# Scan over pairs of states: C rows and part of the B rows come by broadcasting transfers from a small tensor in device memory, and GpSimd computes half of the products du x B in 11 of 16 pairs

## The chip, the cores and the metric

One Trainium2 chip, 8 cores. Each core computes one tile of 128 tokens of one of the two sequences, and a core recomputes all the tokens before its own that it needs; all cores run the same program on different data, with no exchange between them. The metric is the device time in microseconds of the slowest core.

## The reference, cut to what matters

Two decoder layers over x of shape (2, 512, 128). Layer 0 begins with a selective state-space mixer, then cross attention with a silu instead of a softmax over 154 context keys, then a mixture of 8 experts with the top 2. Layer 1 has causal linear attention, softmax cross attention and experts with the top 1. Each part follows a layer norm and is added to the residual. The change lies in the mixer only:

```
x_conv     = silu(conv(x_in) + conv_b)                 # 256 inner channels
ssm_in     = x_conv @ W_xproj.T                        # 1 + 16 + 16 columns
B_ssm, C_ssm = ssm_in[..., 1:17], ssm_in[..., 17:33]   # one row of each per state n
delta      = softplus(dt_raw @ W_dt.T + b_dt)
h[n]       = exp(delta * A[n]) * h[n] + delta * x_conv * B_ssm[n]      # over time, 16 states
y          = sum over n of h[n] * C_ssm[n]
out        = ((y + x_conv * D) * silu(z)) @ W_out.T
```

In the kernel du stands for delta * x_conv, dbu for du times a B row, hst for h, hc for h times a C row, cbc for two C rows spread over all partitions.

## The kernel before, in words

Channels lie on the partitions (128 partitions, DH = 2 halves), tokens along the free dimension. The 512 tokens are done as NB = 2 halves b of S = 256 tokens. The 16 states are done in PAIRS = 8 pairs, so the mixer's loop has 16 steps, p = 0 to 15; p = 8 to 15 belong to b = 1 and start from the last column of the states that p - 8 left. Every engine has its own program in a fixed order, written out by hand, and semaphores tie them together. For a pair p:

- TensorE (L1331 is the helper for every matmul; function `spread`): `rows_b(p)` and `rows_c(p)` spread two B rows and two C rows over 128 partitions by a matmul of a one-hot column (`pickb`) with `parts`, three bfloat16 parts of the rows. B goes to PSUM bank 0 or 6, C to bank 1. `rows_b(p+2)` and `rows_c(p+1)` run in step p. `gather(p-1)` adds the four products hc to y in PSUM with an identity.
- ScalarE: `decay(p, k)` (L1128) writes exp(delta * A[n]) for state k of the pair to PSUM bank 2 or 3, after the scan of state k of p-1. `rows_c(p)` (L1136) copies the C rows from PSUM to cbc, of which there are two buffers. In steps 5 to 15 it also copies results of `soft_unit` (work for layer 1 done early); at p = 10 `variances`, at p = 11 `shifted`, at p = 13 and 14 the first parts of the attention queries.
- VectorE: `enter(p+1)` (L697) makes the products dbu of the next pair in one instruction of 1024 elements, `scan(p, 0)` and `scan(p, 1)` (L711) are two instructions of 256 each. Between them stand, by the step, the preparation of the second half of the tokens (p = 1, 3, 5), `silu_value_rows` (p = 4), `gated(0)` (p = 9), `mixed(0)` and `moments(1, 0)` (p = 10). The last pair's hc (L766) is VectorE's.
- GpSimd: `weigh(p)` (L485; for p = 14 in two parts, L481) makes hc from hst and cbc for p = 0 to 14. Behind `weigh` of some steps stand other instructions in program order: p = 0 masked rows (L419) and `split_keys`; p = 3 `low_keys` (L441), then `large_steps(1)` (L428); p = 8 a product for the attention (L501); p = 10 `norm(1, 0)` (L408) and `norm_shift` (L462, two instructions); p = 13 `less_high_queries` (L448); p = 14 `low_queries` (L455).
- SyncE issues every transfer, in program order, and waits in that order. First the inputs x, then the weight packs (first, inner, mixer with the masks, xatt, soft, moe0, linatt, moe1) without any wait. Then it waits for `low_keys` and issues 32 small transfers that lay the keys into `kz` (L386) and `kz_last` (L387), then 16 that lay the queries into `q_slots` (L391) as their parts come, then the output.

After the loop the attention's first scores (the first matmuls that read q_slots and kz) need the keys' and queries' transfers, and stand in TensorE's program behind `gather(15)`.

Of the kernel before, what the change touches and what calls it, by code (L numbers as in the profile page):

```python
# [83 lines left out]
C_BANK = 1  # L84
# [70 lines left out]
def build(nc, x_d, valid_d, mask_d, maskr_d, pack_d, out_d):  # L155

    with ExitStack() as ctx:
# [48 lines left out]
        cbc = sb("cbc", [P, 2, 2, S])  # L206
# [4 lines left out]
        def room(buffer, at, *shape):  # L211
# [68 lines left out]
            b_psum c_psum da_ready c_ready dbu_ready h_ready hc_ready first_hc_ready last_hc_ready y_added  # L280
# [67 lines left out]

        def weighed(eng, n):
# [17 lines left out]
        def _(sp):  # L367
# [4 lines left out]
            for pk in ("first", "inner", "mixer", "xatt", "soft", "moe0", "linatt", "moe1"):  # L372
                sp.dma_start(w[pk]["all"][:, :], pack_d[pk]).then_inc(s["ld_" + pk], 16)
                if pk == "mixer":
                    sp.dma_start(valid[:, :], valid_d).then_inc(s["ld_valid"], 16)
                    sp.dma_start(mask_i[:, 0, :, :], mask_d).then_inc(s["ld_mask"], 16)
                    sp.dma_start(mask_i[:, 1, :, :], maskr_d).then_inc(s["ld_mask"], 16)


            sp.wait_ge(s["xk_low"], 1)  # L380
            sp.wait_ge(s["kz_zeroed"], 2)
            for slot, (_, k) in enumerate(SLOTS):
                for j in range(2):
# [3 lines left out]
                    sp.dma_start(kz_last[at:at + HD, :, j, :], kparts[rows, k, P:KPAD]).then_inc(s["xk_slots"], 16)  # L387
            for b in range(NB):
# [10 lines left out]
        def _(pool):  # L399
# [70 lines left out]

            def weigh(p):

                pool.wait_ge(s["h_ready"], 2 * p + 2)
                pool.wait_ge(s["c_ready"], p + 1)
# [3 lines left out]
                if p + 2 == NB * PAIRS:  # L478

                    for k in range(2):  # L480
                        nc.gpsimd.tensor_tensor(hc[:, p % 2, k], hst[:, 2 * i + k],  # L481
                                                cbc[:, p % 2, k:k + 1, :].to_broadcast([P, DH, S]),
# [3 lines left out]
                                        cbc[:, p % 2].rearrange("p k (o t) -> p k o t", o=1)  # L486
# [3 lines left out]
            for p in range(NB * PAIRS - 1):  # L490
                weigh(p)
                if p == 0:
                    masked_rows(1)
                    split_keys()
# [51 lines left out]
        def _(dve):  # L546
# [144 lines left out]
            def enter(p):  # L691
# [4 lines left out]
                b = p // PAIRS  # L696
                v.tensor_tensor(dbu[:, p % 2], du[:, b].rearrange("p (o a) t -> p o a t", o=1)  # L697
# [65 lines left out]
            dve.wait_ge(s["c_ready"], NB * PAIRS)  # L763
            dve.wait_ge(s["y_added"], NB * PAIRS - 2)
            for k in range(2):
                v.tensor_tensor(hc[:, 1, k], hst[:, NS - 2 + k], cbc[:, 1, k:k + 1, :].to_broadcast([P, DH, S]),  # L766
# [250 lines left out]
        def _(act):  # L1017
# [30 lines left out]

            def step_abs(b):
# [37 lines left out]
            step_square(0)  # L1087
            step_relu(0)
# [72 lines left out]
            for p in range(NB * PAIRS):  # L1161
# [4 lines left out]
                rows_c(p)  # L1166
                if p == 0:
                    high_part(1)
                    whole_keys()
# [159 lines left out]
        def _(pe):  # L1329
# [59 lines left out]
            def spread(bank, p, row, signal):  # L1389

                for k in range(2):
# [26 lines left out]
            rows_c(0)  # L1418
# [86 lines left out]
            for p in range(NB * PAIRS):  # L1505
# [7 lines left out]
                if p + 1 < NB * PAIRS:  # L1513
                    rows_c(p + 1)
# [18 lines left out]
            def scores(b, g):  # L1533

                if g == 0:
                    pe.wait_ge(s["xk_slots"], 16 * 4 * len(SLOTS))
                    pe.wait_ge(s["xq_slots%d" % b], 16 * len(SLOTS))
                    if b == 0:

                        pe.wait_ge(s["dbu_ready"], NB * PAIRS)  # L1540
                        pe.wait_ge(s["c_ready"], NB * PAIRS)
# [428 lines left out]
```

## Time and profile before

| | us |
|---|---|
| median of 3 runs (205.93 to 207.78) | 207.4 |
| the profiled execution, its own time | 208.59 |
| its span on the slowest core, core 4 | 206.6 |
| spans of the 8 cores | 199.7 to 206.6 |
| busy: TensorE, VectorE, ScalarE, GpSimd | 170.0, 145.5, 102.8, 74.4 |
| TensorE's granted clock, mean of the 8 cores each | 0.917 to 0.949 of 2.4 GHz |

The profile is one execution. Its own time is 2.0 us more than the span (what lies around the first and last instruction) and 1.2 us above the median of the runs. Times in the rows below count from the start of the span. PE is TensorE, PEld its weight load, DVE VectorE, ACT ScalarE, POOL GpSimd, SPq the queue of transfers that SyncE issues.

### The profile page before, as it was taken

How to read it: one execution, taken by the hardware profiler on the slowest of the kernel's cores; microseconds unless marked ns; L12 is line 12 of the kernel's file. 1: busy time of each engine (PE TensorE's matmuls, PEld its weight loads, DVE VectorE, ACT ScalarE, POOL GpSimd, SP SyncE). 2: the span in 40 equal slices, each digit the busy share in tenths (PEclk: the TensorE clock that was granted, in tenths of full speed). 3: DMA queues.
4: the chain of work that ended last, by engine and by line, in shares of the span. 5: the costliest groups of instructions: out<-in, count | busy, mean ns of one | idle time of the engine just before them, and what ended most of it. 6: DMA issues, size and time to landing. Idle time of an engine off the chain costs nothing.

```text
span 206.6 us, 2753 instructions; the slowest of 8 cores (199.7 to 206.6 us)
## 1 busy us (share of the span) xinstructions
PE 170.0 (82%) x895; PEld 105.0 (51%) x898; DVE 145.5 (70%) x327; ACT 102.8 (50%) x253; POOL 74.4 (36%) x71
## 2 busy tenths in 40 slices
PE   7787753987587859999498996996999999995993
PEld 2366531433253435654145742552657976844941
DVE  6658999999999999995964399769510061259335
ACT  2159985846686378893340672056264401047200
POOL 2144065474477567762620168034110000116010
PEclk9889699699999996999969999999579999578799
DMA  6899910000000000120002100000000000000000
GB/s 89 228 359 314 328 79 3 2 0 16 16 16 16 0 0 3 27 52 25 0 3 75 26 2 0 3 2 0 0 0 3 0 3 0 0 0 0 3 0 13
DMA packets 6893, 8.81 MB, mean 43 GB/s; under 512 B 2912, under 2 KB 5728, under 8 KB 6624
## 3 DMA queue, kind: packets, MB, share of 16 engines
q1 hardware_dynamic: 6880, 8.65, 14.6%
q8 instruction: 7, 0.11, 0.2%
q14 instruction: 6, 0.05, 0.1%
HBM read 7.20 MB, written 0.07 MB: 35 GB/s over the span
## 4 chain that ended last, share of the span: by engine, by line
PE 40%; DVE 32%; issue 12%; ACT 8%; DMA 3%; POOL 1%; SPq 1%; POOLq 0%; DVEq 0%; ACTq 0%
PE ps L1331 38%; DVE hst L711 13%; ACT ps L1128 3%; DMA w_inner<-pack_inner 3%; DVE xn L572 2%; DVE dbu L697 1%; PE ps L1339 1%; ACT att L1234 1%; DVE parts L626 1%; DVE relu_u L841 1%; DVE nmx L977 1%; DVE hc L935 1%; DVE nmx L981 1%; POOL rstd L408 1%; DVE oT L869 1%
## 5 line engine op out<-in xcount | busy, mean ns | idle before, releaser
L485 POOL TENSOR_TENSOR hc<-hst,cbc 128x1024 f32<-128x1024 f32 x14 | 33.0, 2358 | 31.3 <-DVE hst L711 31.3
L1331 PE MATMUL ps<-hc,w_first 128*128 128x512 f32 x64 | 33.1, 644 | 4.2 <-POOL hc L485 4.2
L1128 ACT ACTIVATE ps<-delta,acol 128x256 f32<-128x256 f32 x64 | 27.4, 467 | 13.1 <-DVE hst L711 13.0
L408 POOL TENSOR_TENSOR rstd<-veps,mhalf 128x2 f32<-128x2 f32 x10 | 7.4, 736 | 60.4 <-DVE veps L567 58.6
L711 DVE TENSOR_TENSOR_SCAN hst<-ps,hst,dbu 128x256 f32<-128x256 f32 x32 | 21.4, 729 | 0.5 <-issue 0.4
L697 DVE TENSOR_TENSOR dbu<-du,ps 128x1024 f32<-128x1024 f32 x16 | 19.5, 1218 | 1.3
L1331 PE MATMUL ps<-parts,pickb 96*128 96x256 bf16 x64 | 11.6, 286 | 10.2 <-ACT cbc L1136 10.2
L711 DVE TENSOR_TENSOR_SCAN hst<-ps,dbu 128x256 f32<-128x256 f32 x32 | 19.8, 670 | 0.0
L1331 PEld LDWEIGHTS ps<-hc,w_first 128*128 128x128 f32 x64 | 11.6, 196 | 15.7 <-issue 8.9
L1331 PEld LDWEIGHTS ps<-parts,pickb 96*128 96x128 bf16 x64 | 5.8, 104 | 17.3 <-ACT cbc L1136 12.7
L363 POOL TENSOR_TENSOR att<-att,keep 128x512 f32<-128x512 f32 x6 | 8.1, 1344 | 12.7 <-ACT att L1234 12.5
L1331 PE MATMUL ps<-w_moe,xnT 128*128 128x512 f32 (+1 forms) x28 | 11.4, 519 | 0.0
L1331 PE MATMUL ps<-k,w_soft 64*128 64x154 f32 x64 | 10.9, 334 | 0.0
L363 DVE TENSOR_TENSOR att<-att,keep 128x512 f32<-128x512 f32 (+1 forms) x12 | 9.8, 845 | 0.9 <-ACT att L1234 0.7
L1234 ACT ACTIVATE att<-ps 128x512 f32<-128x512 f32 (+1 forms) x18 | 8.2, 525 | 4.2 <-PE ps L1331 4.2
L572 DVE TENSOR_SCALAR xn<-x_res,mv,rstd 128x128 f32<-128x128 f32 x16 | 7.2, 485 | 4.1 <-POOL rstd L408 4.1
L1331 PE MATMUL ps<-parts 128*128 128x512 bf16 x25 | 8.8, 490 | 1.6 <-DVE parts L580 1.2
L1331 PEld LDWEIGHTS ps<-k,w_soft 64*128 64x128 f32 x64 | 9.6, 212 | 0.7 <-issue 0.5
L1136 ACT COPY cbc<-ps 128x512 f32<-128x512 f32 x16 | 9.2, 575 | 0.0
L1339 PE MATMUL ps<-w_first,xn 128*128 128x128 f32 x18 | 4.2, 306 | 5.9 <-DVE xn L572 5.9
L1023 ACT COPY xnT<-ps 128x256 f32<-128x256 f32 x8 | 3.0, 372 | 10.9 <-PE ps L1339 10.9
L1331 PE MATMUL ps<-xc_both,w_mixer 128*128 128x256 f32 (+1 forms) x16 | 5.3, 488 | 3.1 <-ACT zs L1042 2.5
(216 smaller groups left out, 347.5 us busy)
## 6 DMA issues: line engine op xcount, KB each, us to landing
w_soft<-pack_soft SPq DMA_DIRECT2D x1, 2060.0 KB, 17.6
w_xatt<-pack_xatt SPq DMA_DIRECT2D x1, 1041.0 KB, 10.6
q_slots<-qparts SPq DMA_DIRECT2D x16, 64.0 KB, 2.6
w_linatt<-pack_linatt SPq DMA_DIRECT2D x1, 897.0 KB, 20.1
w_moe<-pack_moe SPq DMA_DIRECT2D x1, 588.0 KB, 18.5
w_moe<-pack_moe SPq DMA_DIRECT2D x1, 580.0 KB, 20.9
w_mixer<-pack_mixer SPq DMA_DIRECT2D x1, 520.0 KB, 7.8
w_inner<-pack_inner SPq DMA_DIRECT2D x1, 512.0 KB, 5.7
```

The source lines that it names most:

```text
L363: ops.tensor_tensor(part, part, keep[:, i // 2, b:b + 1, :].to_broadcast([P, heads, S]), ALU.mult).then_inc(s["xm_ready%d" % (i == 1)], 1)
L408: nc.gpsimd.tensor_tensor(rstd[:, b, :], veps[:, b, :], mhalf[:, :], ALU.pow).then_inc(s["rstd_ready"], 1)
L485: nc.gpsimd.tensor_tensor(hc[:, p % 2], hst[:, 2 * i:2 * i + 2], cbc[:, p % 2].rearrange("p k (o t) -> p k o t", o=1) .to_broadcast([P, 2, ...
L572: ins = v.tensor_scalar(xn[:, b, t, :], x_res[:, b * TT + t, :], mv[:, b, t, 0:1], rstd[:, b, t:t + 1], ALU.subtract, ALU.mult)
L697: v.tensor_tensor(dbu[:, p % 2], du[:, b].rearrange("p (o a) t -> p o a t", o=1) .to_broadcast([P, 2, DH, S]), ps[:, B_BANK[p % 2], :].rea ...
L711: ins = v.tensor_tensor_scan(hst[:, n, dh, :], ps[:, DA_BANK[k], half_cols(dh)], dbu[:, p % 2, k, dh, :], first, ALU.mult, ALU.add)
L1023: a.copy(xt(b), ps[:, NORM_BANK[layer, b], 0:S]).then_inc(s["xt_ready"], 1)
L1128: ins = a.activation(ps[:, DA_BANK[k], half_cols(dh)], delta[:, b, dh, :], ACT.Exp, scale=acol[:, dh, n:n + 1])
L1136: a.copy(cbc[:, p % 2].rearrange("p k t -> p (k t)"), ps[:, C_BANK, :]).then_inc(s["c_ready"], 1)
L1234: a.activation(weights[(b * G + g) % 3][:, 2 * i:2 * i + n, :].rearrange("p j t -> p (j t)"), ps[:, SCORE_BANK[i], 0:n * S], ACT.Silu, sca ...
L1331: return nc.tensor.matmul(out, lhsT, rhs, start=start, stop=stop, **kw)
L1339: ins = nc.tensor.transpose(ps[:, NORM_BANK[layer, b], tile_cols(i)], xn[:, b, t, :], ident)
```

## The change: what it does

The B and C rows (32 rows of 256 floats) of each half of the tokens are copied by ScalarE from PSUM to `c_rows` (`rows_copied`), stored to `c_dram` in device memory (`store_rows`), and read back spread over 128 partitions. `spread_c(p)` reads the pair's two C rows (1024 bytes each, next to each other) into one of three cbc buffers, once GpSimd has finished `weigh(p-3)`. For the 11 pairs in POOL_SHARES `spread_b(p)`, just ahead of it, reads the second B row into one of two bbc buffers. In these pairs TensorE spreads one B row, VectorE makes the first half of dbu (512 elements), and GpSimd makes the second half, in `share(p+2)`, which stands right behind `weigh(p)`. TensorE's `rows_c` and ScalarE's `rows_c` are gone. SyncE's program: after xatt come `store_rows(0)` and the spreads of p = 0, 1, 2; then each of the packs soft, moe0, linatt, moe1 is followed by the spread of p = 3, 4, 5, 6; then `store_rows(1)`, the spread of p = 7, the 32 transfers of the keys, the spreads of p = 8 to 15, and the 16 transfers of the queries.

Left out below: names of semaphores, the same indices of cbc in `weigh` and in VectorE's last hc, where `share` is called (behind `weigh(p)`, ahead of the other instructions of the step), where `rows_copied` is called (for b = 0 behind `step_square(0)`, for b = 1 behind `high_part(1)` in step 0; VectorE's `less_high(1)` now waits for it), and the calls of `rows_c` that are gone.

```diff
@@ -81,7 +81,8 @@
 BC_BANK = (3, 7)
 GATE_BANK = (4, 7)
 B_BANK = (0, 6)
-C_BANK = 1
+C_BUFS = 3
+POOL_SHARES = (2, 3, 5, 6, 7, 9, 10, 11, 13, 14, 15)
 DA_BANK = (2, 3)
 Y_BANK = (4, 5)
 MIX_BANK = 4
...
@@ -203,7 +204,10 @@
                                               ("absu", "expu", "lnu", "relu_u", "delta", "du"))
         dbu = sb("dbu", [P, 2, 2, DH, S])
         hst = sb("hst", [P, NS, DH, S])
-        cbc = sb("cbc", [P, 2, 2, S])
+        cbc = sb("cbc", [P, C_BUFS, 2, S])
+        bbc = sb("bbc", [P, 2, S])
+        c_rows = sb("c_rows", [32, S])
+        c_dram = nc.dram_tensor("c_dram", (NB, 32, S), F32).ap()
         hc = sb("hc", [P, 2, 2, DH, S])
         yg = sb("yg", [P, DH, S])
         rest = yg
...
@@ -369,14 +377,53 @@
             xv = x_d.rearrange("(t p) d -> p t d", p=P)
             for b in range(NB):
                 sp.dma_start(x_res[:, b * TT:(b + 1) * TT, :], xv[:, b * TT:(b + 1) * TT, :]).then_inc(s["ld_x%d" % b], 16)
-            for pk in ("first", "inner", "mixer", "xatt", "soft", "moe0", "linatt", "moe1"):
+
+            def load(pk):
                 sp.dma_start(w[pk]["all"][:, :], pack_d[pk]).then_inc(s["ld_" + pk], 16)
+
+            for pk in ("first", "inner", "mixer", "xatt"):
+                load(pk)
                 if pk == "mixer":
                     sp.dma_start(valid[:, :], valid_d).then_inc(s["ld_valid"], 16)
                     sp.dma_start(mask_i[:, 0, :, :], mask_d).then_inc(s["ld_mask"], 16)
                     sp.dma_start(mask_i[:, 1, :, :], maskr_d).then_inc(s["ld_mask"], 16)
 
 
+            def store_rows(b):
+
+                sp.wait_ge(s["rows_copied"], b + 1)
+                sp.dma_start(c_dram[b], c_rows[:, :]).then_inc(s["rows_stored"], 16)
+
+            def spread_b(p):
+
+                b, i = divmod(p, PAIRS)
+                n = POOL_SHARES.index(p)
+                if n >= 2:
+                    sp.wait_ge(s["share_ready"], n - 1)
+                sp.dma_start(bbc[:, n % 2, :], c_dram[b, 2 * i + 1:2 * i + 2].to_broadcast([P, S])
+                             ).then_inc(s["b_ready%d" % (n % 2)], 16)
+
+            def spread_c(p):
+
+                b, i = divmod(p, PAIRS)
+                if i == 0:
+                    sp.wait_ge(s["rows_stored"], 16 * (b + 1))
+                if p in POOL_SHARES:
+                    spread_b(p)
+                if p >= C_BUFS:
+                    sp.wait_ge(s["hc_ready"], p - C_BUFS + 1)
+                sp.dma_start(cbc[:, p % C_BUFS].rearrange("p k t -> p (k t)"),
+                             c_dram[b, NS + 2 * i:NS + 2 * i + 2].rearrange("(o k) t -> o (k t)", o=1)
+                             .to_broadcast([P, 2 * S])).then_inc(s["c_ready%d" % (p % C_BUFS)], 16)
+
+            store_rows(0)
+            for p in range(C_BUFS):
+                spread_c(p)
+            for n, pk in enumerate(("soft", "moe0", "linatt", "moe1")):
+                load(pk)
+                spread_c(C_BUFS + n)
+            store_rows(1)
+            spread_c(C_BUFS + 4)
             sp.wait_ge(s["xk_low"], 1)
             sp.wait_ge(s["kz_zeroed"], 2)
             for slot, (_, k) in enumerate(SLOTS):
...
@@ -385,6 +432,8 @@
                     rows = slice(DK * j, DK * (j + 1))
                     sp.dma_start(kz[at:at + HD, j], kparts[rows, k, 0:P]).then_inc(s["xk_slots"], 16)
                     sp.dma_start(kz_last[at:at + HD, :, j, :], kparts[rows, k, P:KPAD]).then_inc(s["xk_slots"], 16)
+            for p in range(C_BUFS + 5, NB * PAIRS):
+                spread_c(p)
             for b in range(NB):
                 for slot, (q, _) in enumerate(SLOTS):
                     sp.wait_ge(s[("xq_high", "xq_middle", "xq_low")[q]], b + 1)
...
@@ -468,10 +517,19 @@
                                     ALU.is_equal).then_inc(s["keep_ready"], 1)
             masked_rows(0)
 
+            def share(p):
+
+                b, n = p // PAIRS, POOL_SHARES.index(p)
+                pool.wait_ge(s["du_ready"], b + 1)
+                pool.wait_ge(s["h_ready"], 2 * (p - 1))
+                pool.wait_ge(s["b_ready%d" % (n % 2)], 16 * (n // 2 + 1))
+                nc.gpsimd.tensor_tensor(dbu[:, p % 2, 1], du[:, b], bbc[:, n % 2:n % 2 + 1, :].to_broadcast([P, DH, S]),
+                                        ALU.mult).then_inc(s["share_ready"], 1)
+
             def weigh(p):
 
                 pool.wait_ge(s["h_ready"], 2 * p + 2)
-                pool.wait_ge(s["c_ready"], p + 1)
+                c_landed(pool, p)
                 if p >= 2:
                     pool.wait_ge(s["y_added"], p - 1)
                 i = p % PAIRS
...
@@ -694,6 +756,11 @@
                 if p >= 2:
                     dve.wait_ge(s["h_ready"], 2 * (p - 1))
                 b = p // PAIRS
+                if p in POOL_SHARES:
+                    v.tensor_tensor(dbu[:, p % 2, 0], du[:, b], ps[:, B_BANK[p % 2], 0:S]
+                                    .rearrange("p (o t) -> p o t", o=1)
+                                    .to_broadcast([P, DH, S]), ALU.mult).then_inc(s["dbu_ready"], 1)
+                    return
                 v.tensor_tensor(dbu[:, p % 2], du[:, b].rearrange("p (o a) t -> p o a t", o=1)
                                 .to_broadcast([P, 2, DH, S]),
                                 ps[:, B_BANK[p % 2], :].rearrange("p (k o t) -> p k o t", k=2, o=1)
...
@@ -703,6 +770,8 @@
                 b, i = divmod(p, PAIRS)
                 n = 2 * i + k
                 dve.wait_ge(s["dbu_ready"], p + 1)
+                if k and p in POOL_SHARES:
+                    dve.wait_ge(s["share_ready"], POOL_SHARES.index(p) + 1)
                 dve.wait_ge(s["da_ready"], 2 * p + k + 1)
                 if b:
                     dve.wait_ge(s["hc_ready"], p - PAIRS + 1)
...
@@ -1046,6 +1116,15 @@
                 act.wait_ge(s["ssm_psum"], b + 1)
                 a.copy(parts[0:96, b, :], ps[0:96, BC_BANK[b], 0:S]).then_inc(s["part_hi"], 1)
 
+            def rows_copied(b):
+
+                act.wait_ge(s["ssm_psum"], b + 1)
+                if b == 0:
+                    act.wait_ge(s["rest_ready"], 1)
+                else:
+                    act.wait_ge(s["rows_stored"], 16)
+                a.copy(c_rows[:, :], ps[0:32, BC_BANK[b], 0:S]).then_inc(s["rows_copied"], 1)
+
             def step_abs(b):
                 act.wait_ge(s["dt_psum"], b + 1)
                 for dh in range(DH):
...
@@ -1128,12 +1208,6 @@
                     ins = a.activation(ps[:, DA_BANK[k], half_cols(dh)], delta[:, b, dh, :], ACT.Exp,
                                        scale=acol[:, dh, n:n + 1])
                 ins.then_inc(s["da_ready"], 1)
-
-            def rows_c(p):
-                act.wait_ge(s["c_psum"], p + 1)
-                if p >= 2:
-                    act.wait_ge(s["hc_ready"], p - 1)
-                a.copy(cbc[:, p % 2].rearrange("p k t -> p (k t)"), ps[:, C_BANK, :]).then_inc(s["c_ready"], 1)
 
             def soft_unit(u):
 
...
@@ -1398,11 +1472,6 @@
                 if p >= 2:
                     pe.wait_ge(s["dbu_ready"], p - 1)
                 spread(B_BANK[p % 2], p, 0, "b_psum")
-
-            def rows_c(p):
-                if p >= 1:
-                    pe.wait_ge(s["c_ready"], p)
-                spread(C_BANK, p, NS, "c_psum")
 
             tap_rows(0)
             convolved(0)
...
```

## Rows read from the trace of the kernel before

**Rows 1.** The page: span, then busy time, share of the span and instructions of each engine.

```profile
span 206.6 us, 2753 instructions; the slowest of 8 cores (199.7 to 206.6 us)
PE 170.0 (82%) x895; PEld 105.0 (51%) x898; DVE 145.5 (70%) x327; ACT 102.8 (50%) x253; POOL 74.4 (36%) x71
```

**Rows 2.** Windows: length, busy of PE, PEld, DVE, ACT, POOL, clock, DMA share, GB/s.

```profile
57.80:95.40 37.60, 32.30 (x130) 17.89 (x129) 34.67 (x53) 26.25 (x63) 23.64 (x16) 0.95 0.08 19
...
45.20:66.20 21.00, 15.40 (x64) 8.31 (x63) 20.38 (x30) 14.19 (x36) 12.62 (x6) 1.00 0.09 15
```

**Rows 3.** The chain that ended last, two steps of the loop: start, length, what.

```profile
57.79 2.44 DVE hst L711 x4
...
61.46 2.68 DVE hst L711 x4
```

**Rows 4.** Groups by line and shape, window 54 to 91: count, busy, mean ns, idle before.

```profile
L485 POOL TENSOR_TENSOR hc<-hst,cbc 128x1024 f32<-128x1024 f32 x9 | 21.2, 2359 | 14.4 <-DVE hst L711 14.4
...
L1128 ACT ACTIVATE ps<-delta,acol 128x256 f32<-128x256 f32 x36 | 15.3, 467 | 3.5 <-DVE hst L711 3.4
L697 DVE TENSOR_TENSOR dbu<-du,ps 128x1024 f32<-128x1024 f32 x9 | 10.9, 1216 | 0.8
...
L1136 ACT COPY cbc<-ps 128x512 f32<-128x512 f32 x10 | 5.8, 576 | 0.0
...
L501 POOL TENSOR_TENSOR vrd<-vp,w_mixer 128x512 f32<-128x512 f32 x1 | 1.1, 1093 | 0.0
...
L408 POOL TENSOR_TENSOR rstd<-veps,mhalf 128x2 f32<-128x2 f32 x1 | 0.7, 718 | 0.0
...
L720 DVE TENSOR_TENSOR yg<-ps,zs 128x512 f32<-128x512 f32 x1 | 0.7, 661 | 0.0
...
L462 POOL TENSOR_SCALAR shift<-mv,rstd 128x1 f32<-128x1 f32 x2 | 0.5, 264 | 0.1
```

**Rows 5.** Instructions on tile hc: duration in ns (least/median/most), first and last start.

```profile
L481 POOL TENSOR_TENSOR hc<-hst,cbc x2: 1264/1268/1272, 89.2 to 90.4; 128x512 f32<-128x512 f32 x2
```

**Rows 6.** Waits of the queue SP: total us, times, longest.

```profile
SPq L386 <- POOL kparts L441: 36.6, 1, 36.6
```

**Rows 7.** Timeline of SPq, first and last of 32 issues: start, length.

```profile
45.18 0.79 SPq L386 DMA_DIRECT2D kz<-kparts  x1
...
65.49 0.61 SPq L387 DMA_DIRECT2D kz_last<-kparts  x1
```

**Rows 8.** Timeline: POOL's weigh(3), weigh(4), weigh(8), their neighbours, and the loop's end.

```profile
42.35 2.36 POOL L485 TENSOR_TENSOR hc<-hst,cbc 128x1024 f32<-128x1024 f32 x1 [2.64 <-DVE hst L711]
44.66 0.49 POOL L441 TENSOR_TENSOR kparts<-k_rest,kparts 128x160 bf16<-128x160 f32 x1
45.11 1.27 POOL L428 TENSOR_TENSOR relu_u<-relu_u,du 128x512 f32<-128x512 f32 x1
...
47.21 2.36 POOL L485 TENSOR_TENSOR hc<-hst,cbc 128x1024 f32<-128x1024 f32 x1 [0.83 <-DVE hst L711]
...
64.21 2.36 POOL L485 TENSOR_TENSOR hc<-hst,cbc 128x1024 f32<-128x1024 f32 x1 [1.54 <-DVE hst L711]
...
87.53 0.66 POOL L448 TENSOR_TENSOR absu<-absu,qparts 128x256 f32<-128x256 f32 x1
...
95.40 0.60 PE L1331 MATMUL ps<-q_slots,kz 128*128 128x256 bf16 x4
```

**Rows 9.** Transfers: count, KB each, median us from issue to landing.

```profile
x_res<-x SPq DMA_DIRECT2D x2, 128.0 KB, 2.5
...
mask_i<-mask_tail SPq DMA_DIRECT2D x1, 256.0 KB, 8.6
```

**Rows 10.** Timeline of attention masks: DVE first alone, then beside POOL.

```profile
103.25 1.01 DVE L363 TENSOR_TENSOR hst<-hst,keep 128x512 f32<-128x512 f32 x2
...
122.33 2.94 DVE L363 TENSOR_TENSOR hst<-hst,keep 128x512 f32<-128x512 f32 x2
123.56 1.42 POOL L363 TENSOR_TENSOR att<-att,keep 128x512 f32<-128x512 f32 x1
```

More of the change, by code:

```diff
@@ L279, in build @@
             ssm_psum dt_psum part_hi parts_ready relu_ready exp_ready soft_ready small_ready lr_ready du_ready delta_ready
-            b_psum c_psum da_ready c_ready dbu_ready h_ready hc_ready first_hc_ready last_hc_ready y_added
+            b_psum rows_copied rows_stored da_ready c_ready0 c_ready1 c_ready2 b_ready0 b_ready1 share_ready dbu_ready h_ready hc_ready first_hc_ready last_hc_ready y_added
             yg_ready mix_out keep_ready
@@ L347, in normalise, with c_landed @@
                               ALU.mult).then_inc(s["weights_ready%d" % (n >= POOL_WEIGHTS)], 1)
+        def c_landed(eng, p):
+            eng.wait_ge(s["c_ready%d" % (p % C_BUFS)], 16 * (p // C_BUFS + 1))
         def weighed(eng, n):
@@ L481, in weigh @@
                         nc.gpsimd.tensor_tensor(hc[:, p % 2, k], hst[:, 2 * i + k],
-                                                cbc[:, p % 2, k:k + 1, :].to_broadcast([P, DH, S]),
+                                                cbc[:, p % C_BUFS, k:k + 1, :].to_broadcast([P, DH, S]),
                                                 ALU.mult).then_inc(s["first_hc_ready" if k == 0 else "hc_ready"], 1)
@@ L485, in weigh @@
                 nc.gpsimd.tensor_tensor(hc[:, p % 2], hst[:, 2 * i:2 * i + 2],
-                                        cbc[:, p % 2].rearrange("p k (o t) -> p k o t", o=1)
+                                        cbc[:, p % C_BUFS].rearrange("p k (o t) -> p k o t", o=1)
                                         .to_broadcast([P, 2, DH, S]), ALU.mult).then_inc(s["hc_ready"], 1)
@@ L491, in _ @@
                 weigh(p)
+                if p + 2 in POOL_SHARES:
+                    share(p + 2)
                 if p == 0:
@@ L619, in less_high @@
                 dve.wait_ge(s["part_hi"], b + 1)
+                if b:
+                    dve.wait_ge(s["rows_copied"], b + 1)
                 v.tensor_tensor(rest[0:96, b, :], ps[0:96, BC_BANK[b], 0:S], parts[0:96, b, :],
@@ L762, in _ @@
             dve.wait_ge(s["h_ready"], 2 * NB * PAIRS)
-            dve.wait_ge(s["c_ready"], NB * PAIRS)
+            last = (NB * PAIRS - 1) % C_BUFS
+            c_landed(dve, NB * PAIRS - 1)
             dve.wait_ge(s["y_added"], NB * PAIRS - 2)
             for k in range(2):
-                v.tensor_tensor(hc[:, 1, k], hst[:, NS - 2 + k], cbc[:, 1, k:k + 1, :].to_broadcast([P, DH, S]),
+                v.tensor_tensor(hc[:, 1, k], hst[:, NS - 2 + k], cbc[:, last, k:k + 1, :].to_broadcast([P, DH, S]),
                                 ALU.mult).then_inc(s["last_hc_ready"], 1)
@@ L1087, in _ @@
             step_square(0)
+            rows_copied(0)
             step_relu(0)
@@ L1165, in _ @@
                 decay(p, 1)
-                rows_c(p)
                 if p == 0:
                     high_part(1)
+                    rows_copied(1)
                     whole_keys()
@@ L1389, in spread @@
             def spread(bank, p, row, signal):
-                for k in range(2):
+                for k in range(1 if p in POOL_SHARES else 2):
                     n = row + 2 * (p % PAIRS) + k
@@ L1417, in _ @@
             rows_b(0)
-            rows_c(0)
             pe.wait_ge(s["taps_added"], NB)
@@ L1512, in _ @@
                     rows_b(p + 2)
-                if p + 1 < NB * PAIRS:
-                    rows_c(p + 1)
                 if p == 0:
@@ L1540, in scores @@
                         pe.wait_ge(s["dbu_ready"], NB * PAIRS)
-                        pe.wait_ge(s["c_ready"], NB * PAIRS)
                         pe.wait_ge(s["h_ready"], 2 * NB * PAIRS)
```

## The prediction

> **What bounds the kernel now.** First the page and the windows, for the weight of the stage that changes. The kernel is busy on TensorE most of all [rows 1], but the mixer's loop, which ends at 95.40 [rows 8], belongs to VectorE: in the stretch from 57.8 to 95.4 it is busy 34.67 of 37.60 us, GpSimd only 23.64 [rows 2]. Then the chain: in the loop it runs over the scans, four at a time every 3.7 us [rows 3]. A step with nothing extra costs VectorE one enter (1.22 us, of which the next instruction hides 0.08) and four scans (2.42, for b = 1 2.67), so 3.66 and 3.91 us. GpSimd's weigh takes 2.36 us and waits 1.6 us on average for the scans [rows 4]. ScalarE's two decays (1.87) and its copy of C (0.58) [rows 4] lie beside that. So the loop has room on GpSimd and none on VectorE. That is the view for the edits on compute engines. The second view is SyncE's queue, as the change sends what GpSimd needs in every step through it: after the weights it waits 36.6 us for low_keys [rows 6] and then issues the keys' 32 transfers in one block, from 45.18 to 66.10 us, 20.9 us or 0.65 each [rows 7].
>
> **Edits that cost or give little.** ScalarE's copy of C (0.58 a step) and TensorE's rows_c go away. Both lie beside scans, and I count nothing for them: ScalarE's two decays of 0.94 us each still fit under a step. The two rows_copied (about 0.35 us each) stand on ScalarE ahead of work that VectorE takes up later; cover gone, 0.35 once. The first three C spreads are issued before the weights of soft, while VectorE still has the step sizes, two enters and the first scans ahead of weigh(0), far more than a landing of 2.5 us [rows 9]. Step 5 is the first to read the weights of soft, behind weigh(4) at 47 us [rows 8]. Packs that start later leave bandwidth to the first ones, a gain of some tenths at most. All of this: between -0.5 and +0.5, taken as 0.
>
> **VectorE's halved products.** An instruction of 512 elements that reads PSUM takes 0.66 us where enter's 1024 take 1.22 [rows 4], so 0.55 us a step in 11 steps, 6.1 us of work less. This is on the path only as long as GpSimd keeps up.
>
> **GpSimd's share.** Nearest row: the same operation on the same shape, half of weigh(14), 1.27 us [rows 5]. So a step with a share costs GpSimd 2.36 + 1.27 = 3.63 us, where VectorE now needs 3.1 to 3.4. GpSimd becomes the bound in the second half, though each of its steps is still 0.3 shorter than VectorE's 3.91 before. In the Trainium skill, "GPSIMD Engine Reference" (Elementwise, side by side) puts an elementwise product of two tensors at about 2.6 cycles an element at 1.2 GHz. As an estimate that makes a share 1.11 us, and the six shares of the sum below 1.0 us shorter; the row, which contains the start of the instruction, is what I use.
>
> **The two engines beside each other.** Where both work on data in SBUF, they stretch each other: VectorE's pair of masks takes 1.01 us alone and 2.94 beside GpSimd, whose own takes 1.42 [rows 10], where weigh beside scans and enters, which take one operand from PSUM, holds 2.36 [rows 4]. The skill's same page (Specifications) says that the interfaces to SBUF are shared, with contention for VectorE instructions of two SBUF inputs or in a 2-port mode. The trace agrees. In the loop this touches the step sizes of b = 1 (VectorE, four instructions at 47 to 50 us), which would now run beside weigh(4). Bounds by these rows: 0 to +1.1 us on the end of weigh(4). I take 0, as most of weigh(4) lies beside scans.
>
> **The wait that is added: the spreads of b = 1 stand behind the keys' block.** This decides. SyncE's program is: spread of p = 7, block of 32, spread of p = 8, B and C of p = 9, and so on.
>
> 1. The spread of p = 7 waits for weigh(4), since it takes the buffer of p = 4. Weigh(4) ran from 47.21 to 49.57 us [rows 8]. The two halved enters ahead of it (p = 2, 3) put weigh(3) from 42.35 to 41.25. GpSimd then works without a pause: weigh(3) 2.36, share(5) 1.27, low_keys 0.49, large_steps 1.27, to 46.6; weigh(4) ends at 49.0.
> 2. The spread itself 0.65: the block starts at 49.6, not 45.18, and ends at 70.5.
> 3. C of p = 8, then B of p = 9, 0.65 each to issue: the latter starts at 71.2. Landing: between 2.5 us (a load of 128 KB, nothing queued) and 8.6 (256 KB in the crowd of the weights) [rows 9]. In 45 to 66 us the DMA engines are busy 9% [rows 2], so 2.5: 73.7 us.
> 4. GpSimd's order is weigh(7), share(9), weigh(8). Share(9) ends at 75.0, and weigh(8), which began at 64.21 [rows 8], begins there. Nobody can help it: scan(9, 1) waits for share(9), and every later share and weigh is behind it on GpSimd. Without this block weigh(8) would begin at about 61.1.
> 5. From 75.0 GpSimd is behind. Until less_high_queries ends: six weighs (8 to 13) 14.2, five shares (10, 11, 13, 14, 15) 6.35, the product of p = 8 1.1, norm and shift 0.72 + 0.53, less_high_queries 0.66, sum 23.5. One pause: after the shift ScalarE must first do shifted (0.9) and two decays of p = 12, and VectorE those scans, so that weigh(12) waits 1.0. That gives 24.5, so 99.5 us; before it was 88.19 [rows 8].
> 6. From that point the end of the loop is the old one: ScalarE waits for less_high_queries with the last decays behind it, then the last scans, VectorE's hc and the gathers: from 88.19 to 95.40, the attention's first scores [rows 8]. 7.2 us again: 106.7.
>
> So the scores start 11.3 us later than at 95.40. The keys have landed by then (70.5 + 2.5), and after the loop both programs are the same. I carry 11.3 us to the end. By the profiled execution: 208.59 + 11.3 = 219.9; by the median, 1.2 lower, 207.4 + 11.3 = **218.7 us**.
>
> **The rivals.**
>
> *Free rows, faster.* The block holds nobody up: it would have to be issued in under some 10 us (0.3 us each), so that rows of p = 8 and 9 land by 61. Then the halves count. Weigh(7) starts at 57.5, share(9) ends at 61.1, and the sum of point 5 (VectorE makes it wait 0.5 at p = 11 and 0.6 at p = 12, with the pause inside) puts the end of less_high_queries at 85.6, against 88.19: -2.6, 204.8 us. For it speaks that VectorE is the bound and loses 6 us of work; against it, 32 issues at an even 0.65 us [rows 7]. The point from which it decides is weigh(8) before 64 us. Chance 0.07.
>
> *Late rows everywhere, slower still.* All 128 partitions read the same 1 or 2 KB of device memory; no row shows such a transfer. If its landing takes 5 us or more instead of 2.5, share(9) comes that much later and some later shares, whose buffer comes free only two shares before, wait again: +14 to +17, 221.5 to 224.5. Chance 0.10.
>
> *Part is given back.* The path after the block is shorter than I count: GpSimd's next instruction begins 0.05 us before the end of the one before [rows 8], shares take 1.1, or the attention part after the loop, in which ScalarE and GpSimd have much room, takes up 2 to 5 us. +6 to +9, 213.5 to 216.5. Chance 0.16.
>
> *Hardly any change.* The block and the gain cancel to within 1%: weigh(8) would have to start at about 64 to 66. That needs both half the block and the free case. Chance 0.03.
>
> **How the numbers follow.** Forecast as computed, 216.5 to 221.5: 0.64. With the late rows, the part given back and the edges, the range is 213 to 223; it leaves out free rows, no change, and the worst of the late rows. What a measurement of this kernel can tell from no change is about 1%, 2 us. Faster by over 1%: 0.07 (free rows). Within 1%: 0.03. Slower by over 1%: 0.90. The clock of TensorE can move this by 1 to 2 us either way: it stands still for some 9 us before 75, and the mean clocks of the cores already differ by 3%.
>
> **What the changed profile would show.** On SyncE's queue: kz from about 49.6 to 70.5 with no spread between. GpSimd idle from the end of weigh(7) (about 60) to 73.7, in front of share on bbc, released by a DMA. A share of 1.2 to 1.3 us, and a second enter group of 0.66. VectorE, having no room before, idle some 9 to 12 us around 62 to 74, ahead of scan(9, 1). After that weigh and share back to back. The first q_slots matmul at 105 to 108 us. The prediction is wrong if weigh(8) starts before 70, if spreads take much over 2.5 us to land, or if the distance from the first scores to the end, 111.2 us, changes by more than 2.

## The result, and the profile after

The changed kernel takes 223.84 us in the median of 4 runs (222.6 to 224.05), the kernel before 207.58 (205.93 to 207.78): ratio 1.080, 95% interval 1.072 to 1.088. The forecast was 218.7 in a range of 213 to 223. The sign and the long wait at share(9) held, but of 16.3 us more I had 11.3. In the profiled execution core 0 is now the slowest; the spans are 213.6 to 221.9 us. In some executions the cores of one die run slower at a lower clock: medians here are over all executions, ratios over the others alone, and r3 below has too few of those for a ratio.

The page of the changed kernel, lines that answer to [rows 1] (busy time of each engine) and the transfers by tensor (count, KB each, median us from issue to landing):

```profile
span 221.9 us, 2700 instructions; the slowest of 8 cores (213.6 to 221.9 us)
...
PE 168.5 (76%) x852; PEld 102.4 (46%) x855; DVE 145.9 (66%) x327; ACT 94.9 (43%) x239; POOL 88.7 (40%) x82
...
cbc<-c_dram SPq DMA_DIRECT2D x16, 256.0 KB, 4.1
...
bbc<-c_dram SPq DMA_DIRECT2D x11, 128.0 KB, 4.4
```

VectorE's busy time is the same as before (145.9 against 145.5 us) although 6 us of enters are gone. That is the first thing to ask about. The last two lines say that a spread lands after 4 us in the median of all of them, not 2.5.

GpSimd's timeline from weigh(3) to weigh(8), with the idle time before an instruction and what ended it, answers to [rows 8]:

```profile
42.80 2.35 POOL L543 TENSOR_TENSOR hc<-hst,cbc 128x1024 f32<-128x1024 f32 x1 [2.54 <-DVE hst L780]
48.55 1.26 POOL L526 TENSOR_TENSOR dbu<-du,bbc 128x512 f32<-128x512 f32 x1 [3.40 <-DMA bbc<-c_dram]
49.77 0.94 POOL L490 TENSOR_TENSOR kparts<-k_rest,kparts 128x160 bf16<-128x160 f32 x1
50.67 1.26 POOL L477 TENSOR_TENSOR relu_u<-relu_u,du 128x512 f32<-128x512 f32 x1
51.89 2.33 POOL L543 TENSOR_TENSOR hc<-hst,cbc 128x1024 f32<-128x1024 f32 x1
54.19 1.71 POOL L526 TENSOR_TENSOR dbu<-du,bbc 128x512 f32<-128x512 f32 x1
...
64.54 2.35 POOL L543 TENSOR_TENSOR hc<-hst,cbc 128x1024 f32<-128x1024 f32 x1 [0.93 <-DVE hst L780]
80.04 1.26 POOL L526 TENSOR_TENSOR dbu<-du,bbc 128x512 f32<-128x512 f32 x1 [13.16 <-DMA bbc<-c_dram]
81.26 2.35 POOL L543 TENSOR_TENSOR hc<-hst,cbc 128x1024 f32<-128x1024 f32 x1
```

Two shares wait for their row: that of p = 9 for 13.16 us, which I had forecast, and that of p = 5 for 3.40 us, which I had not. SyncE's queue, which answers to [rows 7], shows both causes. The spread of p = 5 is issued 0.5 us behind the 897 KB of linatt, and the keys' block runs from 54.69 to 75.71 us with the next C row behind it:

```profile
37.03 0.43 SPq L382 DMA_DIRECT2D w_linatt<-pack_linatt  x1
37.50 0.43 SPq L403 DMA_DIRECT2D bbc<-c_dram  x1
...
54.69 0.79 SPq L433 DMA_DIRECT2D kz<-kparts  x1
...
75.09 0.62 SPq L434 DMA_DIRECT2D kz_last<-kparts  x1
75.81 0.38 SPq L415 DMA_DIRECT2D cbc<-c_dram  x1
76.24 0.43 SPq L403 DMA_DIRECT2D bbc<-c_dram  x1
```

The landing of two single spreads of the changed kernel, the B row of p = 5 issued at 37.50 and that of p = 9 issued at 76.24:

```profile
bbc<-c_dram SPq DMA_DIRECT2D x1, 128.0 KB, 10.9
...
bbc<-c_dram SPq DMA_DIRECT2D x1, 128.0 KB, 3.6
```

The first scores start at 112.49 us against 95.40 [rows 8], 17.1 later; from there to the end it is 109.4 us against 111.2 before. But this sets core 0 against core 4, the slowest of each execution. In the mean of the eight cores the first scores come at 109.7 us (107.2 to 112.5) against 94.7 (93.2 to 95.9), 15.0 later, and from there to the end it takes 108.2 us against 108.4. So nothing came back behind the scores, and nothing was lost there either, though TensorE's granted clock is 0.862 to 0.912 in the mean of each core, against 0.917 to 0.949 before.

### The profile page after: what moved, and what is told of

Same layout as the page of the kernel before. It is cut to its first block, busy times and chain, and to the rows that moved or that the text cites. A ratio compares the mean times of both kernels' runs of the same rounds, so it can differ in the third digit from the quotient of the medians.

```text
span 221.9 us, 2700 instructions; the slowest of 8 cores (213.6 to 221.9 us)
## 1 busy us (share of the span) xinstructions
PE 168.5 (76%) x852; PEld 102.4 (46%) x855; DVE 145.9 (66%) x327; ACT 94.9 (43%) x239; POOL 88.7 (40%) x82
## 4 chain that ended last, share of the span: by engine, by line
PE 34%; DVE 20%; issue 12%; SPq 10%; DMA 8%; POOL 8%; ACT 6%; POOLq 0%; DVEq 0%; ACTq 0%
PE ps L1405 32%; DMA bbc<-c_dram 7%; DVE hst L780 4%; SPq L434 4%; SPq L433 4%; POOL hc L543 4%; ACT att L1385 2%; DVE xn L632 2%; DVE parts L688 2%; DMA x_res<-x 2%; PE ps L1413 2%; POOL rstd L457 1%; DVE relu_u L911 1%; ACT att L1308 1%; DVE stat L617 1%
## 5 line engine op out<-in xcount | busy, mean ns | idle before, releaser
L1405 PE MATMUL ps<-hc,w_first 128*128 128x512 f32 x64 | 37.3, 711 | 30.1 <-POOL hc L543 29.3
L1405 PEld LDWEIGHTS ps<-hc,w_first 128*128 128x128 f32 x64 | 12.5, 214 | 45.0 <-POOL hc L543 33.4
L526 POOL TENSOR_TENSOR dbu<-du,bbc 128x512 f32<-128x512 f32 x11 | 14.4, 1313 | 16.6 <-DMA bbc<-c_dram 16.6
L1405 PE MATMUL ps<-k,w_soft 64*128 64x154 f32 x64 | 9.3, 300 | 0.0
L1405 PE MATMUL ps<-parts 128*128 128x512 bf16 x25 | 7.9, 452 | 1.5 <-DVE parts L640 1.2
L1405 PEld LDWEIGHTS ps<-k,w_soft 64*128 64x128 f32 x64 | 8.1, 186 | 0.7 <-issue 0.5
L1405 PE MATMUL ps<-w_linatt,absu 128*128 128x512 f32 x12 | 8.3, 844 | 0.0
L760 DVE TENSOR_TENSOR dbu<-du,ps 128x512 f32<-128x512 f32 x11 | 7.6, 687 | 1.0
L1413 PEld LDWEIGHTS ps<-w_first,xn 128*128 128x128 f32 x18 | 2.2, 154 | 10.9 <-DVE xn L632 8.1
```

Source lines behind the costliest of these rows:

```text
L526: nc.gpsimd.tensor_tensor(dbu[:, p % 2, 1], du[:, b], bbc[:, n % 2:n % 2 + 1, :].to_broadcast([P, DH, S]), ALU.mult).then_inc(s["share_rea ...
L1405: return nc.tensor.matmul(out, lhsT, rhs, start=start, stop=stop, **kw)
L1413: ins = nc.tensor.transpose(ps[:, NORM_BANK[layer, b], tile_cols(i)], xn[:, b, t, :], ident)
```

## The experiments

All but r4 and r9 compute the same function. Ratios are against runs of the kernel before on the same chip.

### First set: the queue's order, and the spreads themselves

**r1, the keys' 32 transfers not in one block.**

```diff
-            spread_c(C_BUFS + 4)
             sp.wait_ge(s["xk_low"], 1)
...
+            for slot in range(len(SLOTS)):
+                keys_of(slot)                    # 4 of the 32
+                spread_c(C_BUFS + 4 + slot)
```

> SyncE issues the keys' 32 transfers four at a time behind the spreads of p = 6 to 14, not in one block between p = 7 and 8; the rest is as changed. Queue theory (two waits make the loss: the block of 21.0 us, and share(5), which waits for a B row issued behind a weight pack): only the second wait stays, weigh(8) starts at 68 instead of 81.3, the loop ends 13 us earlier, 210 to 212 us. Slow-broadcast rival (the spreads are so slow that they bind by themselves): GpSimd still waits for bbc in b = 1, 214 to 219. GpSimd-bound rival (a weigh and a share of 3.6 us a step are the loss): 220 or more.

Measured: 211.69 us (211.04 to 213.09), ratio 1.024 (1.018 to 1.030). So 12 of the 16 us are the block. On the slowest core weigh(8) starts at 68.5 us, expected at 68, and the same share(9) waits 1.27 us:

```profile
63.61 2.36 POOL L550 TENSOR_TENSOR hc<-hst,cbc 128x1024 f32<-128x1024 f32 x1 [0.94 <-DVE hst L787]
67.24 1.28 POOL L533 TENSOR_TENSOR dbu<-du,bbc 128x512 f32<-128x512 f32 x1 [1.27 <-DMA bbc<-c_dram]
```

**r2, the four packs together behind the spreads of p = 0 to 2; r3, this and r1.**

```diff
-            for n, pk in enumerate(("soft", "moe0", "linatt", "moe1")):
-                load(pk)
-                spread_c(C_BUFS + n)
+            for pk in ("soft", "moe0", "linatt", "moe1"):
+                load(pk)
+            for n in range(4):
+                spread_c(C_BUFS + n)
```

> The four packs soft, moe0, linatt, moe1 are issued together behind the spreads of p = 0 to 2, so that no pack stands just ahead of the B row of p = 5; the keys' block stays. Queue theory: share(5) starts right behind weigh(3), weigh(4) ends at 49 instead of 54.2, all that follows comes 5.2 us earlier, 218 to 219 us. If the B row of p = 5 was late because its own transfer is slow, share(5) still waits: 222 to 224. If the packs now hold the B rows of p = 2 and 3 up: slower than 224.

> Both edits of the order at once. Queue theory: no wait of GpSimd for a row is left, and what remains is GpSimd's own work with VectorE's halved products, 203.5 to 206.5 us, 1 to 2% under the kernel before. Slow-broadcast rival: waits on bbc or cbc remain in b = 1, 208 to 216. GpSimd-bound rival: no wait is left and it is still slower than the kernel before, 208 or more.

Measured: r2 224.17 us (221.76 to 226.0), ratio 1.077 (1.070 to 1.085); r3 213.41 (212.06 to 215.5), with no interval. Both miss the number I had put first; r2 came out at its third branch, packs that hold up other rows. On its slowest core the row of p = 3 landed 19.1 us after its issue, and share(3) waited 8.31 us. GpSimd in r2:

```profile
44.93 1.26 POOL L527 TENSOR_TENSOR dbu<-du,bbc 128x512 f32<-128x512 f32 x1 [8.31 <-DMA bbc<-c_dram]
```

In these runs a pack delays the rows that are issued next; moving the packs forward moved the wait.

**r4, each spread reads 128 different rows** (values of B and C are other numbers).

```diff
-  c_dram[b, 2 * i + 1:2 * i + 2].to_broadcast([P, S])
+  pack_d["soft"][:, S * p:S * (p + 1)]
```

> The changed kernel with one difference: each spread reads 128 different rows of 1 or 2 KB from a weight pack in device memory, not the same row 128 times. The values of B and C are thus other numbers; the sizes, the order and all waits are the same. If reading one row 128 times is what makes the spreads slow (alone 3.0 to 4.6 us to landing, about 3 us apart in the queue where several follow one another) and starves the packs between them: landings fall to about 2.5 us, the B row of p = 5 lands in 5 us or less, 217 to 220 us. If it is the queue's order and the shape alone: unchanged, 223 to 225.

Measured: 221.06 us (220.18 to 221.22), ratio 1.065 (1.061 to 1.069), 2.8 us under the changed kernel, between the two expectations. On core 0, the slowest in both, the row of p = 5 landed after 8.1 us instead of 10.9, and share(5) waited 0.74 instead of 3.40. The row of p = 9 took 3.6 us there in both; over the eight cores it took 2.9 to 4.4 us (mean 3.3) instead of 3.5 to 5.2 (mean 4.0). Later B and C rows took 2.0 to 3.6 us instead of 2.8 to 4.9. So both are true: with a pack ahead a row still lands late, and reading one row 128 times makes the rows of this queue slower.

### Second set: no pack near the rows

**r5, packs late, block in place; r6, packs late and r1's keys; r7, also each B row one step earlier; r8, r7 without shares.**

```diff
+            spread_b(C_BUFS)                     # r5 to r7: ahead of soft
+            load("soft")
...
+                if b == 0:                       # behind the queries' first 8
+                    for pk in ("moe0", "linatt", "moe1"):
+                        load(pk)
...
+                early_b(p + 1)                   # r7, r8: B of p + 1 ahead of C of p
+                spread_c(p, False)
...
+POOL_SHARES = ()                                 # r8
```

> The changed kernel with the keys' block in its place, but no weight pack near the B rows: the B row of p = 3 is issued ahead of soft, and moe0, linatt, moe1 are issued behind the queries' first 8 transfers, at about 105 us. Packs-ahead theory: shares 3 and 5 do not wait for a row, weigh(4) ends at 49 to 50, the block runs from 50 to 71, 217.5 to 219.5 us. Rival (the spreads are late by themselves): share(5) still waits over 2 us, 222 or more. If the attention waits for the late packs: slower than 219.5, with waits on the packs in the trace.

> Late packs as in r5 and the keys four at a time as in r1. From r1: shares 3 and 5 lose their waits of 1.3 and 0.7 us and the lag ahead of weigh(4), 3 to 4 us in all; the shares of p = 9 and 13 keep theirs of 1.3 each, as their B rows land 5 us after issue beside the keys' transfers: 207 to 209 us. GpSimd-bound rival: not below 209 even where no share waits.

> As r6, but each B row is issued one step earlier, ahead of the C rows of the step before. The last waits on bbc vanish: 204.5 to 207 us by my sum for free rows (2.6 us under the kernel before). GpSimd-bound rival: no wait on bbc or cbc in the trace and still 208 or more.

> As r7 with no pair in POOL_SHARES: only the C rows come by transfers, VectorE makes all the products, TensorE spreads both B rows. VectorE is the bound again with its old steps of 3.66 and 3.91 us: 206.5 to 208.5 us, no change against the kernel before, and 2 to 3 us over r7 if the shares are worth what I counted. If the halves gain nothing once GpSimd is the bound: at or under r7.

Measured: r5 222.28 us (222.03 to 222.74), ratio 1.075 (1.067 to 1.082). Shares 3 and 5 no longer wait and weigh(4) of its slowest core runs from 47.91 to 50.24, as expected. The total misses its range of 217.5 to 219.5: it fell by 1.6 us only, and the interval of its ratio overlaps that of the changed kernel. On that core the row of p = 9 landed after 5.7 us, not 3.6, and share(9) waited longer. Its transfer, and share(9):

```profile
bbc<-c_dram SPq DMA_DIRECT2D x1, 128.0 KB, 5.7
```

```profile
78.13 1.26 POOL L532 TENSOR_TENSOR dbu<-du,bbc 128x512 f32<-128x512 f32 x1 [14.49 <-DMA bbc<-c_dram]
```

By core 0 to 7, the landing of that row in r5 took 4.0, 3.6, 4.9, 5.2, 5.7, 5.7, 3.5, 3.7 us; in the changed kernel 3.6, 3.7, 3.7, 3.5, 3.7, 3.6, 5.0, 5.2.

r6 took 210.26 us (209.25 to 212.49), ratio 1.020 (1.010 to 1.029), 1.3 over the expectation's edge. r7 took 207.74 (206.81 to 208.64, 11 runs), ratio 1.005 (1.000 to 1.009): level with the kernel before, not 2.6 us under it. In r7 no instruction of GpSimd waits for a row any more, on any core. GpSimd's waits for VectorE's scans in r7's loop (total us, times, longest, which is the one ahead of weigh(0)):

```profile
POOL hc L563 <- DVE hst L800: 20.2, 8, 10.4
```

So neither the block nor the rows explain why the halves bring nothing. VectorE's timeline of r7 does, for p = 1 and p = 5:

```profile
28.90 2.18 DVE L708 CAST parts<-yg 32x256 bf16<-32x256 f32 x2
31.12 0.59 DVE L713 TENSOR_TENSOR parts<-yg,parts 32x256 bf16<-32x256 f32 x1
...
47.67 1.97 DVE L730 SCALAR_TENSOR_TENSOR delta<-expu,lnu 128x512 f32<-128x512 f32 x1
49.67 1.64 DVE L740 TENSOR_TENSOR delta<-delta,relu_u 128x512 f32<-128x512 f32 x1
51.34 0.69 DVE L743 TENSOR_TENSOR du<-delta,xc_both 128x512 f32<-128x512 f32 x1
```

and the kernel before has for the first, and for the two long ones of p = 5:

```profile
30.64 1.22 DVE L626 CAST parts<-yg 32x256 bf16<-32x256 f32 x2
...
49.56 0.67 DVE L648 SCALAR_TENSOR_TENSOR delta<-expu,lnu 128x512 f32<-128x512 f32 x1
50.26 0.69 DVE L658 TENSOR_TENSOR delta<-delta,relu_u 128x512 f32<-128x512 f32 x1
```

The CASTs are 0.96 us longer, and the two of p = 5 by 1.30 and 0.95: 3.2 us in these rows. The third one of p = 5, with GpSimd idle beside it, takes 0.69 in r7. In the kernel before, GpSimd isn't idle beside the CASTs; it makes the product with the masks, and they take 1.22 all the same:

```profile
30.17 1.04 POOL L419 TENSOR_TENSOR xc_both<-xc_both,valid_tile 128x512 f32<-128x512 f32 x1
```

So for the CASTs it isn't enough that GpSimd works; what differs in r7 is the share beside them. r8 took 207.81 us (206.84 to 209.5, 10 runs), ratio 1.005 (1.002 to 1.009): as expected against the kernel before, C rows by transfer alone cost between 0.2 and 0.9%. The 2 to 3 us that I had expected between it and r7 are missing: 11 shares on top brought nothing.

### Third set: single rows, contention, and which shares pay

**r9, r5 with r4's source.** 

> r5 (no pack near the B rows, the keys' block in place) with spreads that read 128 different rows, as in r4; the values of B and C are other numbers. In r5 the B row of p = 9 landed 5.2 to 5.7 us after its issue on the four cores that issue it within 0.8 us of one another, 3.5 to 3.7 on cores apart from them. If cores hold one another up by reading single rows at the same moment: 3 to 3.6 us on nearly all cores, 217.5 to 219.5 us. If it is any traffic of several cores at once: 4 to 6 us still, 221 to 223.

Measured: 220.16 us (219.03 to 220.76), ratio 1.063 (1.060 to 1.066), 0.7 over the range. The row of p = 9 landed in 2.8 to 3.2 us on all eight cores, where r5 had 3.5 to 5.7. Single-row reads, not traffic as such, cause the slow landings. Which cores get them stays open: the four slow cores of r5 had 4.9 to 5.7, and cores 1 and 7, which issue in the same 0.9 us by their own clocks as those four, had 3.6 and 3.7.

**r10, r7 with `POOL_SHARES = (7, 9, 10, 11, 13, 14, 15)`.** 

> r7 without the shares of p = 2, 3, 5, 6. Contention theory (in r7 GpSimd works beside VectorE's instructions with two SBUF inputs, which took 1.97, 1.64 and 2.18 us where the kernel before has 0.67, 0.69 and 1.22): they fall back to these times, the first half of the loop runs as before, weigh(1) starts 5.8 us behind weigh(0) and not 6.8, weigh(5) 5.7 behind weigh(4) and not 6.6. The second half is bound by GpSimd at 3.6 us a step, little under VectorE's old 3.9, with its other work on top: 206.5 to 208.5 us. Rival (the halves are worth 0.55 us each wherever they stand): 2 us slower than r7, 209 to 210.

Measured: 206.23 us (204.96 to 207.73, 12 runs), ratio 0.994 (0.991 to 0.998). With four shares fewer it is 1.5 us faster than r7, 0.3 under the range expected, and the intervals of the two ratios lie apart. VectorE in r10, the same instructions:

```profile
30.81 1.21 DVE L708 CAST parts<-yg 32x256 bf16<-32x256 f32 x2
32.05 0.42 DVE L713 TENSOR_TENSOR parts<-yg,parts 32x256 bf16<-32x256 f32 x1
...
49.72 0.67 DVE L730 SCALAR_TENSOR_TENSOR delta<-expu,lnu 128x512 f32<-128x512 f32 x1
50.42 0.69 DVE L740 TENSOR_TENSOR delta<-delta,relu_u 128x512 f32<-128x512 f32 x1
```

The durations of the kernel before are back, and weigh(5) starts 5.7 us behind weigh(4). In the mean of the eight cores, from weigh(0) to weigh(5) it takes 25.1 us here and in the kernel before, and 26.7 in r7, although four halves in that stretch took 2.2 us off VectorE's work. Contention theory held, its rival (0.55 us a half wherever it stands) fell.

**r11, `POOL_SHARES = (7, 9, 11, 13, 15)`.** 

> r7 with shares only at p = 7, 9, 11, 13, 15, so that GpSimd has a step of 2.4 us between two of 3.6 and no share lies beside the step sizes. If what ate the gain was GpSimd becoming the bound in the second half and contention in the first: VectorE bound throughout, five halves of 0.55 us gained, 204.5 to 206.5 us, 0.5 to 1.5% under the kernel before. If the spreads themselves or the thinner work of TensorE cost it: 207 or more.

Measured: 208.19 us (205.89 to 210.22, 13 runs), ratio 1.003 (0.999 to 1.006). Missed, and in the range of its rival (the spreads themselves or TensorE's thinner work). On the profiled core TensorE idled 2.01 us before the gather at 79.70, and then ran at a mean granted clock of 0.64 of 2.4 GHz until 84.4, so part of that stretch at 1.2 GHz (1.00 before and behind it, in r10 1.00 throughout). ScalarE waited 2.95 us for a soft unit there and the last decays came late:

```profile
73.00:79.70 6.70, 3.85 (x19) 2.28 (x17) 6.48 (x12) 6.30 (x18) 5.25 (x6) 1.00 0.28 75
79.70:84.40 4.70, 4.70 (x13) 2.12 (x14) 4.60 (x7) 1.41 (x4) 3.48 (x2) 0.64 0.29 78
```

That isn't shown to be the cause of the 2 us, and the other cores speak against it. Between 73 and 85 us the clock falls on four of the eight cores of r11; it falls on five in the kernel before, whose first scores come no later for it (93.3 to 95.4 us against 93.2 to 95.9 on the other three), on three in r8, and on none in r7, r10 and r12. The spreads alone don't explain the miss either, as r10 and r12 have them too. Why r11 gains nothing stays open.

**r12, r10 without the share of p = 15.** 

> r10 without the share of p = 15, which stands on GpSimd ahead of less_high_queries, for which ScalarE and then the last scans wait (VectorE idle 2.4 us before them in r10). GpSimd-bound at the loop's end: less_high_queries starts 1.3 us earlier, VectorE gives 0.55 of it back, 205.3 to 206.2 us. If VectorE is the bound there: 206.3 to 207.

Measured: 205.24 us (203.82 to 208.08, 12 runs), ratio 0.992 (0.988 to 0.995). The best version: 0.8% under the kernel before, 8% under the change as made. Less_high_queries starts 1.3 us earlier than in r10, as expected (85.2 against 86.5 in the mean of the cores); in the total the intervals of r10 and r12 overlap, so the second step is not shown clear of noise.

## Why the prediction was wrong, point by point

- **SyncE's order (points 1, 2 and 4): right.** The block took 21.0 us (forecast 20.9), and weigh(8) started at 81.3 behind share(9). r1, which spreads the block alone, gives 12.2 us back.
- **Edits that cost little, taken as 0: the step that failed first.** I priced the moved packs by when they are read, and by bandwidth left for the first ones. I didn't price the rows that are now issued behind them. On core 0 share(5) waited 3.40 us for a row issued behind linatt, and weigh(4) ended at 54.2, not 49.0. The rest of these 5.2 us is the two engines beside each other, which I had also taken as 0. Weigh(3) started at 42.80 and not 41.25 (1.6 us; VectorE's CASTs and subtraction of p = 1, at 2.70 us against 1.64, are 1.1 of it, its first instruction of p = 3, at 1.05 against 0.67, another 0.4), and low_keys took 0.94 instead of 0.49. That sums to 5.4, 0.2 too much; I didn't follow that rest. Core 0 is the extreme: on the others share(5) waited at most 1.49 us, and weigh(4) started at 46.4 to 49.9 where core 0 had 51.89.
- **Landing 2.5 us (point 3): too short, the second step that failed.** The row of p = 9 took 3.6 us on core 0 and 4.0 in the mean of the cores. r9, with 128 different rows and no pack near, has 2.8 to 3.2, so 128 partitions reading the same row are about 1 us of it. r4, with other rows, saves 2.8 us in all. On core 0 the landing costs 1.1 us at share(9); issuing the C spreads of p = 7 and 8 took 0.44 us each, start to start, and not 0.65, 0.3 gained.
- **How much each is worth.** In the mean of the cores the first scores came 15.0 us later, 3.7 over the forecast. From weigh(0) to weigh(4) it took 21.6 us, where my sum has 18.7; r5, in which no share before that waits, has 20.1. So about 1.5 is the late rows, 1.4 the two engines beside each other, 1.5 the landing at share(9), and 0.7 came back in the rest. By the whole time only the single rows are clear of noise: r4's ratio of 1.065 lies apart from 1.080, r5's of 1.075 doesn't, and r4 and r9, with different rows, differ by 0.9 us with and without the packs near. So a cost of the packs in the whole time isn't shown; what the trace shows is waits of 0.5 to 3.4 us at share(3) or share(5) on seven of the eight cores, which are gone in r5. The medians moved 16.3, 1.3 more than the mean core: the slowest core is what counts, and the spans of the cores now lie further apart (8.3 us against 6.9).
- **Late rows everywhere, a rival at 0.10.** The time measured lies in its interval, 221.5 to 224.5, but that is luck. Landings of 5 us at share(9) stood on cores 6 and 7 only, and no share behind it waited for its row.
- **GpSimd's sum (point 5): right.** From the end of share(9), 81.30, to the end of less_high_queries, 105.91, it is 24.6 us; forecast 24.5. In part that is luck: weigh(12) waited 1.65 us and not 1.0, and about as much was gained as each instruction begins some 0.04 us before the one ahead of it ends. From there to the scores 6.6, forecast 7.2.
- So the scores of core 0: 17.1 us late = 11.3 + 5.2 + 1.1 - 0.3 + 0.1 - 0.6, with 0.3 in rounding and waking. Of this 17.1 and the 1.8 us that seem to come back behind the scores, a part is the choice of cores, as said above.
- **The two engines beside each other: bounded, but at the wrong place, and then taken as 0.** I asked only how much later weigh(4) would end by instructions beside it. VectorE is what suffers, and earlier too, at p = 1 and 3: 1.4 us on the way to weigh(4). In the changed kernel the addition and the product of p = 5 took 2.74 and 1.64 us instead of 0.69. Those the block hid (GpSimd was waiting for a row until 80 anyway). In the Trainium skill, "GPSIMD Engine Reference" (Specifications) states contention for VectorE instructions with two SBUF inputs; r7 and r10 show 1.97 against 0.67 us with and without GpSimd at work.
- **Free rows, 204.8 us: the kernel it describes ran (r7) and took 207.74.** No row waits, but the contention above had no place in that sum. From weigh(0) to weigh(7) r7 took 33.8 us on its slowest core, where the sum has 29.6; stretched instructions of VectorE at p = 1, 3 and 5 are 3.7 of it. From weigh(7) to the end of less_high_queries it took 28.8, where the sum has 28.1. With the shares taken from where it strikes, and from the end of the loop, r12 gets 205.24.

VectorE in the changed kernel at p = 1, 3 and 5:

```profile
30.17 1.56 DVE L688 CAST parts<-yg 32x256 bf16<-32x256 f32 x2
31.76 1.14 DVE L693 TENSOR_TENSOR parts<-yg,parts 32x256 bf16<-32x256 f32 x1
...
39.77 1.05 DVE L700 SCALAR_TENSOR_TENSOR delta<-du,expu 128x512 f32<-128x512 f32 x1
...
48.94 1.43 DVE L710 SCALAR_TENSOR_TENSOR delta<-expu,lnu 128x512 f32<-128x512 f32 x1
52.03 2.74 DVE L720 TENSOR_TENSOR delta<-delta,relu_u 128x512 f32<-128x512 f32 x1 [1.67 <-POOL relu_u L477]
54.81 1.64 DVE L723 TENSOR_TENSOR du<-delta,xc_both 128x512 f32<-128x512 f32 x1
```

This also answers the question of the busy time: what the halves took off VectorE (6 us), the stretching put back (5.2 us in these rows).

The rows say how the two engines meet. The three of p = 5 end at 50.37, 54.77 and 56.45 us; the instruction of GpSimd that ran beside each ended at 49.81, 54.22 and 55.90. Each time VectorE ends 0.55 us behind GpSimd, however early it began, as if it did its work only then. And low_keys and share(6), which begin while VectorE is still at it, are both 0.45 us longer than elsewhere. So the price is what is left of the other engine's instruction, up to a whole weigh.

## What to carry to other kernels

When data that an engine needs in every step comes through a transfer queue, write the queue's program down in order: every issue ahead of a row counts with its issue time (32 small ones were 21 us), and every large transfer ahead of it with its landing. Move work to an idle engine only at steps where the other engine's instructions aren't held up by it (here those with an operand in PSUM weren't), as a long instruction on one side can cost the other up to its whole length: 11 halves of 0.55 us brought nothing, 6 others 0.8% (r12). Where they stand isn't all of it, as five halves at odd pairs brought nothing either (r11), for a reason not found. And price a moved load by what stands behind it, not only by who reads it.

## What the runs showed of the hardware that was not expected

- A transfer of 128 KB that reads one row of 1 KB 128 times landed after 3.5 to 5.7 us at p = 9, where the same size from 128 different rows took 2.8 to 3.2 (r5 against r9, 8 cores each). "DMA: Bandwidth & Descriptors" of the Trainium skill (Anatomy of one DMA) gives about 2.0 us fixed plus the size over the bandwidth, for transfers issued from GpSimd; these, issued from SyncE, come to 2.3 us by that estimate. The single rows of b = 1 took 2.8 us or more in the changed kernel and in r5; different rows got down to 2.1 (r9).
- With the keys' small transfers between them, four at a time, the spreads of b = 1 took 3.7 to 7.9 us on core 2 of r3, one of its two slowest cores, but 3.0 to 5.0 on core 0. That the small transfers are the cause isn't shown.
- VectorE and GpSimd together: an addition of 512 elements from and to SBUF, 0.69 us alone, took up to 2.74 us, and GpSimd's share 1.71 instead of 1.26 beside it; weigh(4) took 2.79 to 2.82 instead of 2.35 on cores 4, 6 and 7, where it began beside such an instruction. VectorE's instructions with one operand in PSUM, and weigh beside them, didn't change (scans 0.67 to 0.73 before and after, weigh 2.35).
